# A graph network of two layers on one core: aggregation a step later, inverse roots on GpSimd, norms in halves, hop tiles spread evenly, first hop chunks on SyncE's queue

## The diff under test

- TensorE adds the product of step s to `acc` in step s + 1, after the logits of s + 2 and the hops of s + 1; the ring `sq` has 4 buffers in place of 3.
- The inverse square roots (of variance and degree) are made by GpSimd: an integer first guess and three Newton steps, each instruction waiting for the one before. ScalarE's Sqrt and VectorE's reciprocals are gone.
- The normalisations and the scaling of y are done in two halves, in different steps; the chain's steps move.
- Hop-only tiles of a range are spread evenly over its steps 32 to 63 (before: in blocks from slot 6, which is step 24); 12 blocks are kept for the tail, before 8.
- The first two hop chunks of a range are issued by SyncE's queue, in steps 24 and 28, in the order of quarters 0, 2, 1, 3; before, ScalarE's queue issued both in step 17.
- A PSUM bank is chosen per visit by its kind, and waits name the last visit of that bank. The scratch area for dynamic DMA is 1024 in place of 4096.

```diff
-SQR = 3
+SQR = 4
-HOP_SLOT = 6
-KEPT_BACK = 8
+HOP_START = 32
+KEPT_BACK = 12
-MID = dict(evac0=-3, deg=0, evac1=1, deg_rd=1, cols=0, upd=3, relu=4, beta=4, rows=5, stat1=6, root1=7, inv1=8,
-           norm1=8, affine=9, stat2=11, root2=12, inv2=13, norm2=13, y=14, yhi=15, ylo=16, x1=14, keep=17, yt=20, yadd=21)
-FIN = dict(res=-4, z=1, scale=2, bias=3, stat=4, root=5, inv=6, norm=6, out=7)
+MID = dict(evac0=-3, deg=0, evac1=1, deg_rd=1, cols=0, dinv=2, upd=3, relu=4, beta=4, rows=5, stat1=6, inv1=6,
+           norm1a=8, norm1b=9, gamma=9, affine=10, stat2=12, inv2=12, norm2a=14, norm2b=15, ya=16, yb=17, x1=16,
+           yhi=18, ylo=18, keep=19, yt=20, yadd=21, first0=24, first1=28)
+HALVES = (range(KT // 2), range(KT // 2, KT))
+FIN = dict(res=-4, z=1, scale=2, bias=3, stat=4, inv=4, norm=5, out=6)
...
+        units = [(b, c, v) for b, c in todo for v in range(V)]
+        placed = 0
+        for at in range(RANGE):
...
+            upto = len(units) * max(0, at + 1 - HOP_START) // (RANGE - HOP_START)
+            for b, c, w in units[placed:upto]:
+                self.hop(self.tile(b, c, w, True, step), step, 1 if rg + q // 2 >= NC else b % 2)
+            placed = upto
...
-        def load_chunk(eng, hop_only, n, parts=range(A)):
+        def load_chunk(eng, hop_only, n, parts=(0, 2, 1, 3)):
...
+                for n in range(2):
+                    if (c := at_mid(f"first{n}", step)) is not None and c < NC - 1:
+                        sp.wait_ge(x1_kept, DMA * (c + 1))
+                        sp.wait_ge(y_rd, 2 * (c + 1))
+                        load_chunk(sp, True, [i for i, r in enumerate(plan.chunk_range) if r == c + 1][n])
...
+            def link(op):
+                links[0] += 1
+                op.then_inc(chain, 1)
+                pool.wait_ge(chain, links[0])
+
+            def rsqrt(dst, src, plus):
+                link(nc.gpsimd.tensor_scalar(root[:, :], src, plus, None, ALU.add))
+                link(nc.gpsimd.tensor_scalar(dst.bitcast(I32), root[:, :].bitcast(I32), -0.5, float(0x5F3759DF),
+                                             ALU.mult, ALU.add))
+                for n in range(3):
+                    link(nc.gpsimd.tensor_tensor(sd[:, :], dst, dst, ALU.mult))
+                    link(nc.gpsimd.tensor_tensor(sd[:, :], sd[:, :], root[:, :], ALU.mult))
+                    link(nc.gpsimd.tensor_scalar(sd[:, :], sd[:, :], -0.5, 1.5, ALU.mult, ALU.add))
+                    link(nc.gpsimd.tensor_tensor(dst, dst, sd[:, :], ALU.mult))
+
+            def inverse():
+                rsqrt(rstd[:, :], mv[:, :, 1], EPS)
+                link(nc.gpsimd.tensor_scalar(sd[:, :], mv[:, :, 0], -1.0, None, ALU.mult))
+                return nc.gpsimd.tensor_tensor(nmr[:, :], sd[:, :], rstd[:, :], ALU.mult)
...
-            def first_chunks(c):
-                act.wait_ge(x1_kept, DMA * (c + 1))
-                act.wait_ge(yhi_rd, c + 1)
-                for i in [i for i, r in enumerate(plan.chunk_range) if r == c + 1][:2]:
-                    load_chunk(act, True, i)
...
-            def deviation1(c):
-                act.wait_ge(var1, c + 1)
-                act.wait_ge(deg_rd, c + 1)
-                nc.scalar.activation(root[:, :], degs[:, :], ACT.Sqrt)
-                nc.scalar.activation(sd[:, :], mv[:, :, 1], ACT.Sqrt, bias=eps_col[:, :]).then_inc(sd1, 1)
...
-                if step < GATES:
-                    aggregate(step)
+                if 0 < step <= GATES:
+                    aggregate(step - 1)
```

More of the change, by code:

```diff
@@ L7 @@
 F32R = mybir.dt.float32r
+I32 = mybir.dt.int32
 ALU = mybir.AluOpType
@@ L57 @@
     col: int
+    bank: int
     first_hop: int
@@ L60 @@
     fused: bool = False
+    before: int = -1
 class Plan:
@@ L73, in __init__ @@
         self.add_tail()
+        self.visits.sort(key=lambda w: w.last_hop)
+        for n, w in enumerate(self.visits):
+            w.before = max((m for m, u in enumerate(self.visits[:n]) if u.bank == w.bank), default=-1)
+        for t in self.hops:
+            t.visit = next(n for n, w in enumerate(self.visits)
+                           if (w.block, w.col) == (t.block, t.col))
     def tile(self, block, col, v, hop_only, step):
@@ L84, in tile, with hop @@
         return t
-    def hop(self, t, step, fused):
+    def hop(self, t, step, bank):
+        t.hop = len(self.hops)
         if t.v == 0:
-            self.visits.append(Visit(t.block, t.col, len(self.hops), fused=fused))
-        t.hop, t.visit = len(self.hops), len(self.visits) - 1
+            self.visits.append(Visit(t.block, t.col, bank, t.hop, fused=not t.hop_only))
         if t.v in SPLIT_V:
@@ L94, in hop @@
         self.hops_of[step].append(t)
-        self.visits[-1].last_hop = t.hop
+        next(w for w in self.visits if (w.block, w.col) == (t.block, t.col)).last_hop = t.hop
     def add_range(self, rg):
         todo = [(b, rg - 1) for b in range(2 * rg)]
-        back = todo[2 * rg - (KEPT_BACK - len(self.kept)):] if rg == NC - 1 else []
+        back = todo[2 * rg - KEPT_BACK:] if rg == NC - 1 else []
         todo = todo[:len(todo) - len(back)]
-        for q in range(SLOTS):
-            col, own = (rg + q // 2) % NC, 2 * rg + q % 2
[L103 to L123, removed]
@@ L124, in add_range @@
-        self.kept += todo + back
+        self.kept += back
+        units = [(b, c, v) for b, c in todo for v in range(V)]
+        placed = 0
+        for at in range(RANGE):
+            step = len(self.hops_of)
+            self.hops_of.append([])
+            self.tiles_of.append([])
+            q, v = divmod(at, V)
+            col, own = (rg + q // 2) % NC, 2 * rg + q % 2
+            t = self.tile(own, col, v, False, step)
+            t.gate = len(self.gates)
+            self.gates.append(t)
+            if col < rg:
+                self.hop(t, step, 0)
+            upto = len(units) * max(0, at + 1 - HOP_START) // (RANGE - HOP_START)
+            for b, c, w in units[placed:upto]:
+                self.hop(self.tile(b, c, w, True, step), step, 1 if rg + q // 2 >= NC else b % 2)
+            placed = upto
@@ L134, in add_tail @@
             for b, col, v in units[n:n + 2]:
-                self.hop(self.tile(b, col, v, True, step), step, False)
+                self.hop(self.tile(b, col, v, True, step), step, b % 2)
         for _ in range(12):
@@ L186, in build @@
         degs, root, sd, rstd, nmr = (sb(n, [P, KT]) for n in ("degs", "root", "sd", "rstd", "nmr"))
+        guess = sb("guess", [P, KT], I32)
         stats = sb("stats", [P, KT, 6])
@@ L223, in build @@
             "xt_ps", "xt_rd", "mt_ps", "mt_rd", "m_ps", "m_rd", "k_ps", "khi_rd", "klo_rd", "qhi_rd", "qlo_rd")
-        acc0_out, acc1_out, deg_ps, deg_rd, upd_ps, relu_rd, rows_ps, var1, sd1, inv1, n_rd, beta_rd, gam_rd, n2_rd = sems(
-            "acc0_out", "acc1_out", "deg_ps", "deg_rd", "upd_ps", "relu_rd", "rows_ps", "var1", "sd1", "inv1", "n_rd",
+        acc0_out, acc1_out, deg_ps, deg_rd, upd_ps, relu_rd, rows_ps, var1, inv1, n_rd, beta_rd, gam_rd, n2_rd = sems(
+            "acc0_out", "acc1_out", "deg_ps", "deg_rd", "upd_ps", "relu_rd", "rows_ps", "var1", "inv1", "n_rd",
             "beta_rd", "gam_rd", "n2_rd")
[L227 to L230, removed]
+        var2, inv2, x1_rd, y_rd, yhi_rd, ylo_rd, yt_ps, yt_added, chain = sems(
+            "var2", "inv2", "x1_rd", "y_rd", "yhi_rd", "ylo_rd", "yt_ps", "yt_added", "chain")
+        z_ps, z_rd, zb_rd, zr_rd, var3, inv3, o_rd = sems(
+            "z_ps", "z_rd", "zb_rd", "zr_rd", "var3", "inv3", "o_rd")
         block = ctx.enter_context(nc.Block())
@@ L281, in visits_before @@
         def visits_before(step):
-            return sum(len(h) and sum(t.v == 0 for t in h) for h in plan.hops_of[:step])
+            return sum(sum(t.v == V - 1 for t in h) for h in plan.hops_of[:step])
         def hops_before(step):
@@ L290, in build @@
         fused_loads = [(rg, c) for rg in range(NC) for c in range(rg - 1)]
-        late = [n for n, w in enumerate(visits) if w.first_hop >= hops_before(plan.tail) and w.col < NC - 2]
         def y_of(t):
@@ L297, in y_of @@
                 return fused_loads.index((rg, t.col)) % 2
-            if t.gate < 0 and t.visit in late:
-                return (len(fused_loads) - 1) % 2
             return len(fused_loads) % 2 if t.col == NC - 1 else 2
@@ L443, in add_beta, with gamma @@
                 nc.gpsimd.tensor_tensor(res, res, vec_all[:, 1:2, :].to_broadcast([P, KT, D]), ALU.add).then_inc(beta_rd, 1)
+            def gamma(c):
+                rows = mid_tiles(c)[3]
+                pool.wait_ge(n_rd, 2 * (c + 1))
+                nc.gpsimd.tensor_tensor(by_slot(rows), by_slot(rows), vec_all[:, 0:1, :].to_broadcast([P, KT, D]),
+                                        ALU.mult).then_inc(gam_rd, 1)
             def affine(c):
                 rows, res = mid_tiles(c)[3], mid_tiles(c)[2]
-                pool.wait_ge(n_rd, c + 1)
```

(82 more changed lines are left out.)

37 lines of the change are left out of this document (7 added, 30 removed).

## The computation

```
x: 8192 x 128, adj: 8192 x 8192 (float32, 256 MB)

# layer 0
messages = x @ W_msg + b_msg
q, k = messages @ W_q, messages @ W_k
gates = sigmoid(q @ k.T / sqrt(128) + gate_bias) * adj * adj
updated = relu(concat([x, gates @ messages], 1) @ W_upd + b_upd)
x1 = layernorm(x + layernorm(updated) * gamma + beta)

# layer 1
a_hat = adj + I
d = rsqrt(a_hat.sum(-1))
h = (a_hat * d[:, None] * d[None, :]) @ x1
out = layernorm(x1 + relu(h @ W1 + b1))
```

## Where the time went without the edit

| | before |
|---|---|
| time, median of 3 | 2998.48 us (2998.05 to 3000.09) |
| profiled execution | 2996.48 us, its span 2994.4 us |
| TensorE matmul busy | 2635.8 us, 88% of the span |
| GpSimd busy | 1991.5 us, 67% |
| VectorE busy | 1728.8 us, 58% |
| ScalarE busy | 1516.8 us, 51% |
| granted TensorE clock, mean | 0.936 of full speed |
| moved by DMA | 588.28 MB, 196 GB/s over the span |

### Its profile

The page is one execution under the profiler, slowest core; times in us unless marked ns, Lnnn a source line. Parts: engine busy times, 40 slices in busy tenths (PEclk is TensorE's granted clock), DMA queues, the critical chain, the costliest instruction groups (busy, mean ns, idle before and its releaser), DMA issues.

```text
span 2994.4 us, 25977 instructions
## 1 busy us (share of the span) xinstructions
PE 2635.8 (88%) x8326; PEld 1587.0 (53%) x8326; DVE 1728.8 (58%) x1929; ACT 1516.8 (51%) x1729; POOL 1991.5 (67%) x1321
## 2 busy tenths in 40 slices
PE   7888969987998799969998799987999879997765
PEld 4555535554565466536664466644666546664443
DVE  5555647665656575547555466654665546656454
ACT  4555645564456455545456454464454644443233
POOL 4666548675776578748877577665777767775443
PEclk9999989998999899979999899998999989999887
DMA  9888978979887897879777787786877677849994
GB/s 223 211 211 224 211 193 190 203 188 204 196 190 184 227 235 157 192 181 271 179 183 181 201 226 209 173 196 169 225 207 188 168 189 211 228 112 217 200 198 105
DMA packets 494686, 588.28 MB, mean 196 GB/s; under 512 B 18387, under 2 KB 453334, under 8 KB 494550
## 3 DMA queue, kind: packets, MB, share of 16 engines
q10 hardware_dynamic: 254144, 327.45, 43.5%
q1 hardware_dynamic: 240406, 259.17, 36.7%
HBM read 548.54 MB, written 38.01 MB: 196 GB/s over the span
## 4 chain that ended last, share of the span: by engine, by line
PE 64%; DMA 11%; issue 6%; POOL 6%; ACT 5%; DVE 4%; ACTq 3%; SPq 1%; DVEq 0%; POOLq 0%
PE acc L765 23%; PE lg L750 18%; PE hop_ps L790 12%; PE hop_ps L797 10%; DMA nat_g<-in_adj 5%; DMA nat_h<-in_adj 4%; ACTq L266 3%; DMA nat_h<-in_x 2%; POOL degp L433 2%; POOL degp L431 2%; POOL adj_lo L437 1%; DVE sq L905 1%; DVE adjT L898 1%; ACT lg L561 1%; ACT nat_h L589 1%
## 5 line engine op out<-in xcount | busy, mean ns | idle before, releaser
L765 PE MATMUL acc<-sq,m_sb 128*128 128x512 f32 x2048 | 1022.5, 624 | 192.1 <-DVE sq L905 192.0
L905 DVE TENSOR_TENSOR sq<-lg,sq 128x1024 f32<-128x1024 f32 x512 | 621.5, 1214 | 752.7 <-ACT lg L561 752.4
L750 PE MATMUL lg<-q_sb,k_sb 128*128 128x512 f32 x3072 | 1027.3, 471 | 2.4 <-issue 2.4
L561 ACT ACTIVATE lg<-lg,gb_col 128x1024 f32<-128x1024 f32 x512 | 556.4, 1087 | 916.4 <-PE lg L750 809.7
L437 POOL TENSOR_TENSOR adj_lo<-adjT,adj_hi 128x1024 fp32r<-128x1024 f32 x256 | 609.3, 2381 | 581.0 <-ACT adj_hi L568 580.7
L898 DVE STREAM_TRANSPOSE adjT<-nat_g 128x1024 f32<-128x1024 f32 x512 | 623.7, 1226 | 318.3 <-DMA nat_g<-in_adj 182.2
L750 PEld LDWEIGHTS lg<-q_sb,k_sb 128*128 128x128 f32 x3072 | 597.7, 195 | 357.9 <-issue 244.1
L431 POOL TENSOR_TENSOR degp<-degp,adjT 128x512 f32<-128x512 f32 x496 | 635.0, 1280 | 105.6 <-DVE adjT L898 70.8
L765 PEld LDWEIGHTS acc<-sq,m_sb 128*128 128x128 f32 x2048 | 397.2, 198 | 548.3 <-issue 315.0
L433 POOL TENSOR_TENSOR degp<-degp,adjT 128x512 f32<-128x512 f32 x496 | 634.4, 1279 | 38.9
L557 ACT ACTIVATE sq<-adjT 128x1024 f32<-128x1024 f32 x512 | 537.9, 1051 | 69.9 <-DVE adjT L898 64.3
(11 more groups left out here) (95 smaller groups left out, 685.9 us busy)
## 6 DMA issues: line engine op xcount, KB each, us to landing
nat_g<-in_adj SPq DMA_DIRECT2D x260, 512.0 KB, 8.9
nat_g<-in_adj ACTq DMA_DIRECT2D x252, 512.0 KB, 7.1
nat_h<-in_adj ACTq DMA_DIRECT2D x172, 512.0 KB, 9.2
nat_h<-in_adj SPq DMA_DIRECT2D x116, 512.0 KB, 7.8
k_sb<-k_split ACTq DMA_DIRECT2D x56, 1024.0 KB, 8.7
m_sb<-messages ACTq DMA_DIRECT2D x56, 512.0 KB, 6.2
y_s<-y_split SPq DMA_DIRECT2D x21, 512.0 KB, 10.5
k_split<-k_sb SPq DMA_DIRECT2D x8, 1024.0 KB, 5.4
```

Source lines behind the costliest of these rows:

```text
L561: nc.scalar.activation(lg[g % 2][:, :], lg[g % 2][:, :], ACT.Sigmoid, bias=gb_col[:, :], scale=float(D) ** -0.5).then_inc(probs, 1)
L750: last = nc.tensor.matmul(lg[g % 2][:, bank(slot)], k_sb[j % 2][:, kp, tile_at(2 * t.v + slot)], q_sb[:, qp, bank(h)], start=(kp == 0 and ...
L765: last = nc.tensor.matmul(acc[:, bank(h)], m_sb[j % 2][:, tile_at(2 * t.v + slot)], sq[g % SQR][:, bank(slot)], start=(at in (0, V) and sl ...
L905: nc.vector.tensor_tensor(sq[g % SQR][:, :], lg[g % 2][:, :], sq[g % SQR][:, :], ALU.mult).then_inc(gated, 1)
```

## On the chip

Faster: a run takes 2.9% less time than it did.

The changed kernel takes 2909.95 us (median of 4 executions, 2907.16 to 2913.92) against 2998.27 us before. The ratio is 0.9709, with a 95% interval of 0.9692 to 0.9725; by the ratio that is 87 us less, and the medians lie 88 us apart. The profiled execution took 2913.92 us, its span is 2912.0 us. The mean granted TensorE clock is 0.949, before 0.936.

A forecast was written before the change was run, and what follows sets the result against it. TensorE was taken as saturated inside ranges and held at range ends by ScalarE. The terms 2998 - 105 - 56 + 35 + 11 gave 2883 us; the prediction was 2885 us, range 2815 to 2960.

The forecast's parts named there:

- Where the loss lies: Range ends: TensorE, saturated away from them, loses about 38 us per boundary, held there by ScalarE.
- 270 us of loss: TensorE at the seven range boundaries: about 38 us lost at each, from 199 against 322 matmuls.
- 105 us for taking the first hop chunks off ScalarE and spreading them over two steps: Range ends: sigmoids no longer wait behind ScalarE's issues and gate chunks are starved less; 15 us gained per boundary.
- slow case: Range ends and tail: GpSimd's chains of 12 us or more, SyncE delaying gate chunks, full tail cost; about 3030 us, slower 0.10.
- 56 us for roots, table loads, halves and late aggregation: Range ends: roots, table switches and whole normalisations no longer block sigmoids, late aggregation hides the rest; 8 us per boundary.
- 35 us given back to GpSimd's chains: Range ends: three GpSimd chains of some 5 us each make it lag while DMA brings first chunks; 5 us lost per boundary.
- 11 us lost in the tail: DMA-saturated tail: four moved hop blocks, 8 MB, take 36 us there and free some 25 us of TensorE before.

## Looking back

### Why the prediction was right in its direction and wrong in its main reason

**The main cause.** The aggregation one step later is the largest part of the outcome: put alone into the kernel before it gained 52 us (ratio 0.9828), and undone alone in the changed kernel it cost 44 us of the 87 us. With it alone, TensorE waits for VectorE's product 155.8 us in 34 waits instead of 192.0 us in 53, although ScalarE stands for its own issues as long as before (110.5 against 104.8 us). TensorE now has the product of the step before to add while it would have waited for this step's. The stalls become fewer and shorter, and with them the half-speed matmuls behind a long stall. Two further parts of 18 us each were measured by undoing them in the changed kernel: sending the first two hop chunks of a range in steps 24 and 28 instead of both in step 19, and norms and scaling in halves. 52 + 18 + 18 = 88 us against 87 us measured, but this closeness is partly luck: with the aggregation's 44 us of the changed kernel the sum is 80 us, the roots on GpSimd, if anything, cost some 10 us, and each of these figures is uncertain by 7 to 11 us. Up to some 17 us may belong to parts that were not tried by themselves: the even spread of hop tiles, the blocks moved to the tail, the PSUM banks.

**Where the loss lies: right.** The prediction said that TensorE is saturated inside the ranges and loses its time at the range ends. The changed kernel leads by 81 us at the start of range 6; in the 100 us behind the fifth range end TensorE went from 199 to 265 matmuls. Its 270 us of loss, seven times 38 us, were read from this one range end. TensorE's waits for the product before were 28 to 37 us in each of ranges 1 to 5, but 17.4 and 10.4 us in ranges 6 and 7.

**105 us for taking the first hop chunks off ScalarE and spreading them over two steps: this step failed.** The prediction said that ScalarE's issue of these chunks is what holds TensorE at the range ends, and credited nearly all of ScalarE's 104.8 us of issue time as TensorE's loss. The block did vanish (14.9 us after). But with the issue alone moved to SyncE's queue the kernel before gained 25 us, and with late aggregation in place 4 us more than without the move, within the uncertainty. With the issue put back on ScalarE in the changed kernel, ScalarE stood 85.0 us and the time did not grow (ratio 0.9679 against 0.9709). What was worth something in the changed kernel was the moment at which the chunks are sent, 18 us. In place of the lost block came waits for data: with the issue alone moved, the transposes' wait for gate chunks grew from 182 to 246 us. The prediction had named this danger for its slow case, that SyncE's queue delays the gate chunks in place of ScalarE. The trace shows one way: SyncE stood 172.2 us for `y` ahead of the hop chunks, and its own quarters of the gate chunks came behind them, once 24 us after ScalarE's quarters of the same chunk instead of 6.5 us. What the 4 MB do to the gate chunks by themselves stays open.

**56 us for roots, table loads, halves and late aggregation: right in kind, too small and wrongly composed.** Late aggregation was put down as what "hides what is left" and is alone worth 44 to 52 us; halves are worth 18 us; the roots, named first, bring no gain: with Sqrt and reciprocals back the kernel took 2904 us. The table loads that Sqrt costs ScalarE are real, but TensorE's wait with them is 97.6 us against 92.8 us without. ScalarE's timeline in the kernel before, early in range 5, shows one:

```profile
1593.97 1.05 ACT L557 ACTIVATE sq<-adjT 128x1024 f32<-128x1024 f32 x1
1595.04 1.28 ACT L584 ACT_TABLE_LOAD   x1
1596.33 0.21 ACT L584 ACTIVATE root<-degs 128x8 f32<-128x8 f32 x1
```

The Trainium skill, page "ScalarE: Activation LUTs", section "What ACT_TABLE_LOAD costs", gives 1283 ns for the load, which the trace confirms at 1.28 us, and 2.66 us for a switch with its drain; here the load starts 0.02 us after the activation before it has ended, and the next activation 1.29 us after the load does, so the measured cost of a switch is half of that.

**35 us given back to GpSimd's chains: mis-sized.** Their length was right: a chain runs from 1189.43 to 1193.97 us, 4.5 us where 5 was estimated.

```profile
1189.43 0.23 POOL L478 TENSOR_SCALAR root<-mv 128x8 f32<-128x8 f32 x1 [2.40 <-DVE mv L983]
...
1193.77 0.20 POOL L490 TENSOR_TENSOR nmr<-sd,rstd 128x8 f32<-128x8 f32 x1
```

But taking the chains out changed the time by some 10 us only, if at all (2904 us, ratio 0.9675 against 0.9709, the intervals overlapping). And the place was wrong: up to the start of the tail the kernel without the chains is 4 us behind, and its tail is 16 us shorter (317.4 against 333.4 us). There ScalarE's last norms wait 112.0 us for GpSimd's inverse roots. The degree sums, which the chains were feared to delay, did not hold up the transposes: that wait fell from 122.6 to 7.3 us.

**11 us lost in the tail: not confirmed as a net loss, and its part in the tail was priced too high.** The prediction gave four moved blocks 36 us in the tail and took back 25 us of TensorE's time before it. The tail grew by 33 us, from 300.2 to 333.4 us, but with the roots off GpSimd it takes 317.4 us in the profiled execution, so about 17 us of it go to the four blocks and 16 us to the roots. Ranges 6 and 7 together became 34.5 us shorter; how much of this the moved blocks freed was not separated from the other parts.

The forecast of 2885 us was 25 us too low. The term of the hop chunks was credited 80 to 87 us too much, late aggregation and halves up to 14 us too little (70 against 56 us), and some 25 us too much was given back for GpSimd. The errors partly cancelled, so the time came out nearer than the reasons.

### What to carry to other kernels

Where a saturated engine stands only in bursts because others deliver irregularly, give it one more finished item to work on (here one buffer and one step of delay) before taking each cause of the bursts away: that shortened TensorE's wait although ScalarE stood as long as before, and with it in place the removal of ScalarE's issues, worth 25 us before, was worth nothing that shows. Time that an engine spends issuing transfers is not yet time that the kernel loses. Before moving an issue to another engine, look at what that engine's own stream carries: a wait and a burst put there hold up every load behind them. Ask which wait would end last if this one were gone, and move the bytes in time as well. And look at a stretch by its parts: two kernels that took the same from range 6 on differed by 34 us inside it, one way and back.

### What the runs showed of the hardware

- Eight quarters of 512 KB moved from ScalarE's to SyncE's stream in the same step, behind a wait of up to 27.2 us, doubled the longest wait for other chunks (11.6 to 22.6 us), of which SyncE also issues half. In the changed kernel, sent in two portions four steps apart and with no such wait, the longest is 11.3 us; sent together in step 19, five and nine steps earlier, behind a wait of up to 14.5 us, it is 26.3 us.
- Six issues of 512 KB in a row occupied ScalarE's stream for 11.8 us.
- Sixteen dependent instructions of GpSimd on 128x8 elements took 4.5 us, 0.20 to 0.24 us each with some 0.08 us between them.
